# Transposing the normalised tiles of the latent part with DMAs issued by ScalarE

## The edit

In the latent part a turn is now a transposing DMA from `xn` to `xnT`, issued by ScalarE at the place in its order where it copied before. TensorE has nothing to do for it and uses no PSUM bank. The latent products of a chunk wait for four DMA semaphores, one for each tile of a chunk. VectorE's next use of an `xn` buffer waits for the DMA that reads it, where it waited for TensorE. The order `first_order` is as it was. The other lines only count `t_ps` from another start.

```diff
@@ tensor_program
             for g, (kind, c, i) in enumerate(FIRST):
                 b = g % 8
                 xt = xnT[c % 2]
-                if kind == "T":
-                    transposes(b, c * 4 + i)
-                elif kind == "LAT":
+                if kind == "LAT":
                     if i == 0:
-                        e.wait_ge(sem["xnT0"], 4 * (c + 1))
+                        for t in range(4):
+                            e.wait_ge(sem["xnF%d" % t], 16 * (c + 1))
@@ scalar_program
                     if c >= 2:
                         e.wait_ge(sem["kr_ps"], c - 1)
                     L = c * 4 + i
-                    e.wait_ge(sem["t_ps"], L + 1)
-                    e.copy(out=xnT[c % 2][:].rearrange("p (k j) -> p k j", k=8)[:, :, i * 128:i * 128 + 128],
-                           in_=bankbf(b).rearrange("p (k j) -> p k j", k=8)).then_inc(sem["xnT0"], 1)
+                    e.wait_ge(sem["xn"], L + 1)
+                    e.dma_start_transpose(out=xnT[c % 2][:].rearrange("p (k j) -> p k j", k=8)[:, :, i * 128:i * 128 + 128],
+                                          in_=xn[L % 4][:]).then_inc(sem["xnF%d" % i], 16)
@@ vector_program, normalise
                 if 0 <= M < nt:
-                    e.wait_ge(sem["t_ps"], M + 1)
+                    e.wait_ge(sem["xnF%d" % (M % 4)], 16 * (M // 4 + 1))
                 elif 2 * nt <= M < 3 * nt:
-                    e.wait_ge(sem["t_ps"], M - nt + 1)
+                    e.wait_ge(sem["t_ps"], M - 2 * nt + 1)
```

More of the change, by code:

```diff
@@ L350, in build @@
         sems("first_ld", "const_ld", "tab_one", "ones_set", "vst_set", "w_ffn", "w_wo", "w_kw", "w_vw", "w_qw", "w_ow")
-        sems("ln_st", "ln_mv", "ln_ve", "ln_rstd", "xn", "t_ps", "xnT_a", "xnT_d", "xnT_m")
-        sems(*["xa_ld%d" % i for i in range(8)], "xnT0", "w_lat", "w_up")
+        sems("ln_st", "ln_mv", "ln_ve", "ln_rstd", "xn", "t_ps", "xnT_a", "xnT_d", "xnT_m", "xnF0", "xnF1", "xnF2", "xnF3")
+        sems(*["xa_ld%d" % i for i in range(8)], "w_lat", "w_up")
         for c in range(NC):
@@ L612, in transposes @@
                 ins.then_inc(sem["t_ps"], 1)
[L613 to L616, removed]
+                drained[b] = ("xnT_a" if L % 2 else "xnT_d", (L - 2 * nt) // 2 + 1)
             def wait_turned(gc):
@@ L978, in turned @@
             def turned(b, L):
-                e.wait_ge(sem["t_ps"], L - nt + 1)
+                e.wait_ge(sem["t_ps"], L - 2 * nt + 1)
                 t = L % 4
```

## The program it belongs to

```python
x = x + attn_a(layernorm(x), ...)       # x: (8, 4096, 1024), one of the 8 on each core

def attn_a(x, ...):                     # x is the normalised input
    c_q = x @ W_DQ                      # 1024 -> 256
    Qc, Qr = c_q @ W_UQ, rope(c_q @ W_QR)       # 16 heads
    c_kv = x @ W_DKV                    # 1024 -> 256
    Kc, V = c_kv @ W_UK, c_kv @ W_UV
    Kr = rope(x @ W_KR)                 # 1024 -> 32, shared by all heads
    ...                                 # scores clipped to +-80, causal softmax, then W_O
x = x + ffn(layernorm(x)); x = x + attn_b(layernorm(x)); x = x + ffn(layernorm(x))
```

## The kernel as it stood

| | before |
|---|---|
| median of 3 runs | 3030.42 us |
| the profiled execution's own time | 3028.71 us |
| its span (slowest core) | 3027.2 us |
| spans of the 8 cores | 3007.6 to 3027.2 us |
| PE busy | 2713.1 us (90%) |
| ACT busy | 2000.6 us (66%) |
| DVE busy | 1757.4 us (58%) |
| transposing copies of the latent part (L994, ACT) | 32 x 1012 ns |

### Profiler output for the unedited kernel

The page is one execution under the profiler, slowest core; times in us unless marked ns, Lnnn a source line. Parts: engine busy times, 40 slices in busy tenths (PEclk is TensorE's granted clock), DMA queues, the critical chain, the costliest instruction groups (busy, mean ns, idle before and its releaser), DMA issues.

```text
span 3027.2 us, 50924 instructions; the slowest of 8 cores (3007.6 to 3027.2 us)
## 1 busy us (share of the span) xinstructions
PE 2713.1 (90%) x13967; PEld 1188.5 (39%) x14240; DVE 1757.4 (58%) x3617; ACT 2000.6 (66%) x2532; POOL 748.7 (25%) x1039
## 2 busy tenths in 40 slices
PE   5889898889888988887999998999999997699999
PEld 3433343334333433333444443444444442244443
DVE  6666766666666766654444554666666654344543
ACT  3589999999999999994544453455555553345445
POOL 3311111111111011213322221233333323254431
PEclk9999999999999999999999998999999997699999
DMA  9200000000000000442645360111111103134442
GB/s 226 76 22 6 10 6 10 6 10 6 10 6 8 6 10 6 82 114 60 117 133 144 116 164 17 34 33 42 33 34 33 35 12 79 50 101 140 122 136 91
DMA packets 140490, 177.43 MB, mean 59 GB/s; under 512 B 76224, under 2 KB 109888, under 8 KB 140096
## 3 DMA queue, kind: packets, MB, share of 16 engines
q1 hardware_dynamic: 134464, 154.23, 17.4%
q0 software_dynamic: 5760, 19.93, 4.2%
HBM read 124.97 MB, written 50.33 MB: 58 GB/s over the span
## 4 chain that ended last, share of the span: by engine, by line
PE 70%; ACT 13%; DVE 8%; issue 6%; DMA 2%; POOL 1%; ACTq 0%; SPq 0%; DVEq 0%; POOLq 0%
ACT pt L1019 11%; PE psum L715 10%; PE psum L752 9%; PE psum L804 7%; PE psum L771 7%; PE psum L794 7%; PE psum L881 4%; PE psum L862 3%; PE psum L946 3%; PE psum L871 3%; PE psum L907 2%; PE psum L903 2%; PE psum L783 2%; PE psum L925 2%; PE psum L816 2%
## 5 line engine op out<-in xcount | busy, mean ns | idle before, releaser
L1019 ACT ACTIVATE pt<-psum 128x1024 bf16<-128x1024 f32 (+3 forms) x1152 | 1041.6, 950 | 74.7 <-PE psum L715 60.2
L715 PE MATMUL psum<-QB,KB 128*128 128x512 bf16 (+3 forms) x2259 | 638.1, 362 | 93.9 <-ACT pt L1019 79.9
L752 PE MATMUL psum<-pt,VB 128*128 128x512 bf16 (+3 forms) x2256 | 635.7, 362 | 67.8 <-DVE accs L1258 47.0
L1243 DVE TENSOR_SCALAR pt<-pt 128x1024 bf16<-128x1024 bf16 x896 | 422.0, 483 | 356.3 <-ACT pt L1019 354.0
L1051 ACT ACTIVATE hid<-psum,b_s 128x512 bf16<-128x512 f32 x512 | 351.3, 687 | 355.3 <-PE psum L794 349.1
L1480 POOL TENSOR_TENSOR atn<-accs,lnd 64x512 bf16<-64x512 f32 x128 | 165.7, 1295 | 1071.8 <-ACT lnd L1032 1048.4
L1364 DVE TENSOR_REDUCE mx<-psum 128x1 f32<-128x384 f32 (+2 forms) x512 | 255.0, 539 | 232.9 <-PE psum L907 213.8
L715 PEld LDWEIGHTS psum<-QB,KB 128*128 128x128 bf16 x2304 | 183.0, 97 | 423.8 <-issue 346.9
L752 PEld LDWEIGHTS psum<-pt,VB 128*128 128x128 bf16 x2304 | 216.3, 97 | 312.6 <-issue 113.6
L1132 ACT ACTIVATE pc<-psum 128x1024 bf16<-128x1024 f32 (+2 forms) x192 | 190.4, 992 | 218.3 <-PE psum L929 218.3
L794 PE MATMUL psum<-pl,W_v 128*128 128x512 bf16 x1007 | 301.7, 380 | 6.1 <-DVE atc L1379 4.3
(11 more groups left out here) (121 smaller groups left out, 3376.4 us busy)
## 6 DMA issues: line engine op xcount, KB each, us to landing
xa<-x SPq DMA_DIRECT2D x32, 512.0 KB, 9.3
att<-aD SPq DMA_DIRECT2D x16, 1024.0 KB, 9.3
xr<-x SPq DMA_DIRECT2D x32, 512.0 KB, 11.0
x2D<-xr SPq DMA_DIRECT2D x32, 512.0 KB, 3.0
xc<-x2D SPq DMA_DIRECT2D x32, 512.0 KB, 4.7
xr<-x2D SPq DMA_DIRECT2D x32, 512.0 KB, 8.2
out<-xr SPq DMA_DIRECT2D x32, 512.0 KB, 2.7
aD<-atn SPq DMA_DIRECT2D x64, 128.0 KB, 1.9
```

The lines of the kernel that those rows point to most:

```text
L715: ins = e.matmul(bank((g % 2) * 2 + h, o, 512), KB[s][h][:, u * 128:u * 128 + 128], QB[s][h][:, c * 512 + o:c * 512 + 512], start=True, st ...
L752: ins = e.matmul(bank(4 + h, o, 512), VB[p // 2 % 2][:, vo + h * 64:vo + h * 64 + 128], pt[(g - LAG) % 6][:, h * 512 + o:h * 512 + 512], s ...
L1019: e.activation(out=pt[g % 6][:].rearrange("p (h j) -> p h j", h=2)[:, :, o:512], in_=psum[:, (g % 2) * 1024:(g % 2) * 1024 + 1024] .rearra ...
L1243: e.tensor_scalar(out=pg, in0=pg, scalar1=P_HI, scalar2=P_LO, op0=ALU.min, op1=ALU.max).then_inc(sem["pt_rdy"], 1)
```

## Measured

The kernel now needs 1.6% more time.

| | before | after |
|---|---|---|
| median | 3030.42 us | 3077.38 us (3075.56 to 3078.71, 4 runs) |
| ratio, 95% interval | | 1.0156 [1.0132, 1.018] |
| profiled execution's time / span | 3028.71 / 3027.2 us | 3076.74 / 3075.2 us |
| first latent product | 31.05 us | 57.38 us |
| first latent product of the last chunk | 137.23 us | 186.79 us |

A forecast was written before the change was run, and what follows sets the result against it. Each latent chunk was taken to start when its last transposed tile is in place, not by TensorE's load. Delays over eight chunks sum to about 13.5 us, none made good later: 3044 us, range 3032 to 3062 us.

The forecast's parts named there:

- the path of an ordinary chunk: Latent part: last latent evictions, three issues (3.7 us) and two key evictions (1.2 us), then the fourth transpose's issue and landing.
- two terms of the sum: Latent chunks' delays: first two start 1 to 3 us late, third and fourth add 3 and 2, last four 1.4 each.
- 5.4 us for a landing there: First 65 us, DMA engines full with x and weights: each transpose taken to land 5.4 us after its issue.
- The period of an ordinary chunk: Last four latent chunks: fourth transpose issued at 120.8, landing at 123.9, 1.4 us later than the copy did.
- turns into waiting: Latent chunks: TensorE's list, some 2 us shorter per chunk, gains nothing, since chunks wait for their transposed input.
- The rival that the forecast named: Latent chunks: if issuing does not hold ScalarE, transposes land by about 120.4, each chunk gains about 2 us, 3016 us.

## Afterwards

### Why the prediction was wrong

The forecast was a small loss of 14 us (3044 us, at most 3062); the loss was 47 us (3030.4 to 3077.4). The direction was right, and so was the path of an ordinary chunk; two terms of the sum were not.

**The main cause: transposing DMAs beside loads on full DMA engines.** The forecast saw that the engines are full in the first 65 us, and took 5.4 us for a landing there, the longest that the feed-forward parts showed. That step failed. The first chunk's transposes landed in 8.9 to 32.0 us, one issue held ScalarE's queue for 20.8 us, and the first latent product started 26.3 us late where 1 to 3 us had been forecast. The 5.4 us came from the feed-forward parts, where the engines were 30% busy on average (1405 to 2975 us), and said nothing of a full stretch. With the other loads held back, the same four transposes landed in 3.1 us (median) and the first product started at 27.8 us. The total stayed at 3078.0 us, since the collision went to the second chunk (landings up to 26.6 us). With the first chunk turned by TensorE it was the second that waited 16 us (3069.5 us), and with the first four turned by TensorE the fifth chunk's period was 25.2 us in place of 14.5 (3050.1 us). Each time it was a chunk whose transposes ran beside loads on engines that were full, or that the transposes filled.

**The traffic itself was left out of the sum.** The forecast counted when a transpose lands, not what it takes from the engines. Four tiles took 5.7 us of all 16 engines with little beside them. Between 18 and 50 us the engines moved 7.86 MB against 7.93 MB before, with 0.5 MB of it transposes: the x tiles came later too (4.73 MB on their queue, not 5.30). VectorE then waited 14.5 us for its `xn` buffers, because a transpose that has not landed keeps one. In the kernel whose transposes are issued between the latent evictions, four tiles and 2.61 MB on the queue of the x loads took 23 us where the two apart take 14.6. In the changed kernel at 48 to 58 us a mix took no longer than its parts, so this loss is no rule, and its condition stays open. The Trainium skill, "DMA: Bandwidth & Descriptors", section "Queues, rings and completion order", says that each DMA engine goes round the queues packet by packet. One pair of runs is in line with it, and another is not. With the first chunk turned by TensorE and the x loads cut from rows of 4 KB to 1 KB, the landings beside them fell from at most 20.0 to 13.8 us. With the rows cut in the changed kernel, the first two landings fell from 32.0 to 26.4 us at most, but those of the fifth chunk rose from 5.9 to 8.5 us. The total stayed both times (3069.5 and 3069.9 us, 3077.4 and 3077.6 us). The Trainium skill, "Advanced Engine Details and Errata", section "X-Bar Transpose (TRN2)", calls such transposes as fast as regular DMAs. Measured here were 184 GB/s for them (1.05 MB in 5.7 us) against 294 GB/s for the queue of the x loads (1.84 MB in 6.3 us), and the measurement decides.

**The period of an ordinary chunk was put at 1.4 us over the 14.5 (2 and 3 us for the third and the fourth chunk) and was 2.6 to 5.5 us over.** Take the period from 151.14 to 169.71 us. The chain of after in that stretch (start, us, what):

```profile
151.14 8.74 PE psum L661 x31
...
160.08 1.25 ACTq L990
...
164.38 4.71 DMA xnT<-xn
169.09 0.62 issue
169.71 7.99 PE psum L661 x31
```

The path was as forecast: latents, three issues with the key evictions between, the landing of the fourth. The queue was held for 1.25 us by each issue, as read from SyncE's (1.23), and the fourth issue came 3.8 us after the end of the last latent eviction (160.55 and 164.38 us), where 4.9 us had been forecast. Three sizes were off the other way. The landing took 4.7 us, not 3.1. Between the landing and the product 0.6 us passed, where the copy before the change had 0.24. And the latents took 8.9 us and not 7.3, since the granted clock is lower behind the idle gap: 0.77 in 125 to 140 us, a mix of the two levels of 1.2 and 2.4 GHz, after TensorE had stood idle for 5.9 us. Over the seven chunks behind a gap the first 16 latent products (on `W_wdkv`), which take 3.45 us a chunk at the full clock, took 11.2 us more together. The forecast said that TensorE's shorter list "turns into waiting" and did not price what the waiting does to the clock. The Trainium skill, "TensorE: Matmul & The Clock Gate", Part 1, has this rule: idle halves the clock, and sustained work brings it back. The trace agrees. Extra products in the gaps, which fill them, brought the 3.45 us back in five of seven chunks and won some 7 us of the 47 (3070.5 us), so the clock is the smaller share.

**The rival that the forecast named, a gain of 14 us if issuing costs ScalarE nothing, was wrong in its condition:** issuing did hold the queue. With ScalarE's issues moved between the latent evictions, the last three periods, whose transposes landed in 3.1 to 4.4 us, were 13.8 us on average, under the 14.5 of before. So there the removed copies and products were worth something, once the issue was early. Two chunks whose transposes landed slowly beside loads took 28 and 30 us, and the whole kernel 3067.8 us.

How the loss divides, from the traces: the last chunk starts 49.6 us late, of which the kernel's time shows 47. 26.3 us are of the first chunk, shown to be the collision; the first two chunks together were forecast at 3 us. 23.2 us are of the seven later periods. The first of these was no longer than before (18.4 and 19.0 us), the six others were 18.5 us on average, not 14.5. With all later x loads left out, the seven periods still took 18.6 us on average (3067.2 us in all), so that most of the 23 us is the late issue, the landing and the clock, and not the x loads. Why these periods are uneven, 17 to 20 us, and why landings without x loads beside them still reach 5.3 us, is not explained.

### What to carry to other kernels

A DMA in place of on-chip work must be priced in the stretch where it runs: read the DMA share there first, and where it is near 1 take no landing time from a quieter part of the kernel. Here the same transpose landed in 3.1 us in one place and in 32.0 us in another, and holding other loads back only moved the collision to the next chunk. Where such a DMA was issued early enough for its landing to be hidden, a chunk became shorter than before; where it was issued late, its landing stood bare. Ask also what its buffers hold up while it is under way. And time taken from TensorE in a chain that waits for something else turns into an idle gap, which can cost clock behind it.

### What the hardware showed

- A transposing DMA on full DMA engines: 32.0 us to landing beside weight and x loads, 3.1 us with those loads held back. Its issue held ScalarE's queue for 20.8 us, 1.25 us otherwise.
- Transposes (1.05 MB) and the queue of the x loads (2.61 MB) together took 23 us in one stretch, where the two apart need 14.6 us. In another, 0.60 and 2.29 MB took no longer than apart.
- With the first chunk turned by TensorE, rows of 1 KB in place of 4 KB in the loads shortened the transposes' longest landing beside them from 20.0 to 13.8 us, and left the kernel's time as it was.
- ScalarE's queue issued a DMA 0.12 us after the start of an eviction on the same engine (159.96 and 160.08 us), and did not wait for its 0.59 us to end.
